# A graph network on one core: the scatters of six steps back ahead of the gathers in GpSimd's step of the message stage

## The chip, the core and the metric

The kernel runs on one core of a Trainium2 chip. The metric is device time in microseconds, the median of three runs. Engines are named as in the profile: PE is TensorE, DVE is VectorE, ACT is ScalarE, POOL is GpSimd; SP only issues transfers.

## What is computed

```
h = relu(layernorm(x))                                  # x: 50000 x 128
msg = relu(concat(h[src], h[dst], w) @ W1 + b1) @ W2 + b2   # 25000 edges, sorted by dst
agg = segment_max(msg, dst), zero where a node has no edge
x = x + relu(concat(h, agg) @ U1 + c1) @ U2 + c2
h = relu(layernorm(x))
y = leaky_relu(normalised segment_sum over edges and self loops of (h @ W) + bias)
x = x + batchnorm(y)
```

## The kernel before, in words

The program has four parts: set-up (0 to about 60 us of the profile), the message stage (about 60 to 920), the graph-convolution stage, and the output stage. The change lies in the message stage alone.

The message stage has EG = 49 steps. Tile i is 512 edges (128 partitions x 4) and two node tiles of 512 rows. Each engine has its own program with a `step(i)`, and semaphores tie them together. `steps(...)` writes the first 8 steps and the last one out, and runs the others in a hardware loop of four steps a pass, since the buffers are rings of four. The work on one tile is spread over several steps (`back(n, ...)` is the tile n steps back):

- POOL, `gather(i)`: eight indirect transfers (L297), 128 rows of x each, fill `xg` for tile i. It waits for `a_ge >= i-3`, which `add_edges` of tile i-4 gives when it has written `xe` (L742), and for two others.
- DVE, in its step i-1: `statistics(i)` (L781) reads what `gather(i)` brought, once all eight have landed; `moments(i)` (L791) follows a few instructions later, behind `finish` of tile i-4.
- ACT, at the same step: `deviations(i)` (L895) needs those moments; behind it come `update_relu` (L890), then `node_h` and `store` of tile i-4, which send `h1n` to `h_d` with two transfers (L883) and `he` to `he_d` (L885).
- POOL, `scatter(i)`: four indirect transfers (L643) put the finished edge rows `he` over their nodes' rows in `h_d`. It waits for the index (`a_pi`), for the rows (`a_he`), and, since it must overwrite the node rows, for the landings of the two `h1n` stores of tile i (`a_h1`).

POOL executes in order, so whatever stands first in its step holds up what follows. `hold` is a wait that also counts a semaphore up. DVE's step runs `normalise(i)`, `add_edges(i-2)`, `add_nodes(i-2)`, `scan_step(i-1)`, `statistics(i+1)`, `place_indices(i+3)`, `finish(i-3)`, `moments(i+1)`, `edge_relu(i-3)`, `statistics1(i-2)`.

Of the kernel before, what the change touches and what calls it, by code (L numbers as in the profile page):

```python
# [51 lines left out]
def gnn_kernel(nc, x, src, dst, w, W1, b1, W2, b2, U1, c1, U2, c2, W, bias, gamma, beta, out):  # L52
# [50 lines left out]
    with ctx:  # L103
# [143 lines left out]
        def hold(eng, signal, value):  # L247

            if not isinstance(value, int) or value > 0:
                eng.wait_ge(signal, value)  # L250
                eng.sem_inc(s_held, 1)  # L251

        def steps(eng, n, step, first=8, last=1):


            assert first % 4 == 0 and (n - last) % 4 == 0
            for i in range(first):
                step(i, i % 4, i // 4)
            with eng.Fori(first // 4, (n - last) // 4) as h:  # L259
                for k in range(4):  # L260
                    step(4 * h + k, k, h)
            for i in range(n - last, n):
                step(i, i % 4, i // 4)

        def back(n, i, k, h):

            return i - n, (k - n) % 4, h + (k - n) // 4

        def there(i):

            return not isinstance(i, int) or 0 <= i < EG

        def fill2(k, h):

            return 2 * h + k // 2
# [15 lines left out]
        def gather(g, i, k, h):  # L291

            hold(g, a_tr, i - 3)
            hold(g, a_ge, i - 3)
            hold(g, a_gi, 2 * i + 2)
            for j in range(2 * J):
                g.indirect_dma_start(  # L297
                    out=xg[k][:, j * D:(j + 1) * D], out_offset=None, in_=x[:, :],
                    in_offset=bass.IndirectOffsetOnAxis(ap=get_idx[k][:, j:j + 1], axis=0),
                    bounds_check=N - 1, oob_is_err=False).then_inc(a_get[k], 16)  # L300
# [97 lines left out]
        with nc.Block() as block:  # L398
            @block.gpsimd
            def _(g):  # L400

                g.memset(dst_a[:, :], N).then_inc(s_blank, 1)
                g.memset(prev_a[:, :], -1).then_inc(s_blank, 1)
                g.memset(next_a[:, :], N).then_inc(s_blank, 1)
                g.memset(src_a[:, :], 0).then_inc(s_blank, 1)
                g.memset(w_a[:, :], 0.0).then_inc(s_blank, 1)

                g.iota(bound_i[:, :], pattern=[[0, 1]], base=G, channel_multiplier=G).then_inc(s_bound, 1)
                g.memset(ident[:, :], 0.0).then_inc(s_id, 1)
                g.wait_ge(s_id, 1)  # L410
                g.affine_select(out=ident[:, :], in_=ident[:, :], compare_op=ALU.not_equal, fill=1.0,
                                base=0, pattern=[[-1, P]], channel_multiplier=1).then_inc(s_id, 1)

                for to, of in zip(sorted_d, (src, dst, w)):
                    g.dma_start(to.rearrange("e o -> (e o)"), of[:]).then_inc(s_seen, 16)
                g.wait_ge(s_seen, 16 * 3)
                g.wait_ge(s_order, 4)
                unsorted = g.value_load(misorders[0:1, 0:1])
                with g.If(unsorted > 0):
                    sort_edges(g)  # L420
                g.sem_inc(s_sorted, 1)
                gather(g, 0, 0, 0)
# [158 lines left out]
        def late_rows(g, table, of, width, landing, signal, indexed):  # L581

            g.wait_ge(s_flag, 4)
            late = g.value_load(any_late[0:1, 0:1])
            with g.If(late > 0):
                with g.Fori(0, EG) as i:
                    g.dma_start(landing[:, :], block_rows(of, i)).then_inc(signal, 16)
                    g.tensor_copy(put_idx[0][:, :], late_t[:, cols(i, J)]).then_inc(indexed, 1)  # L590
                    hold(g, signal, 80 * i + 16)
                    hold(g, indexed, EG + i + 1)
                    for j in range(J):
                        g.indirect_dma_start(
                            out=table[:, :], in_=landing[:, j * width:(j + 1) * width],
                            out_offset=bass.IndirectOffsetOnAxis(ap=put_idx[0][:, j:j + 1], axis=0),
                            in_offset=None, bounds_check=N - 1, oob_is_err=False).then_inc(signal, 16)
                    hold(g, signal, 80 * i + 80)
# [33 lines left out]
        with nc.Block() as block:  # L632
            @block.gpsimd
            def _(g):
                def scatter(i, k, h):
                    hold(g, a_pi, i + 1)
                    hold(g, a_he, i + 1)


                    for d in range(2):  # L640
                        hold(g, a_h1[2 * (k % 2) + d], 16 * fill2(k, h) + 16)
                    for j in range(J):
                        g.indirect_dma_start(  # L643
                            out=h_d[:, :], in_=he[k][:, j * D:(j + 1) * D],
                            out_offset=bass.IndirectOffsetOnAxis(ap=put_idx[k][:, j:j + 1], axis=0),
                            in_offset=None, bounds_check=N - 1, oob_is_err=False).then_inc(a_put[k], 16)

                def step(i, k, h):
                    if not isinstance(i, int) or i > 0:
                        gather(g, i, k, h)  # L650
                    if there(back(6, i, k, h)[0]):
                        scatter(*back(6, i, k, h))
                steps(g, EG, step)
                for i in range(EG - 6, EG):
                    scatter(i, i % 4, i // 4)
                for k in range(4):
                    g.wait_ge(a_put[k], 64 * ((EG + 3 - k) // 4))
                    g.wait_ge(a_lin[k], 16 * ((EG + 3 - k) // 4))
                    g.wait_ge(a_h1[k], 16 * ((EG + 1 - k // 2) // 2))
                late_rows(g, h_d, he_d, D, he[0], a_late, a_pi)  # L660
# [777 lines left out]
```

## Time and profile before

| | |
|---|---|
| median of three runs | 1598.87 us (1597.38 to 1599.94) |
| the profiled execution, its own time | 1591.98 us |
| its span | 1590.4 us |
| POOL busy | 1036.2 us (65%) |
| DVE busy | 1082.5 us (68%) |
| PE busy | 1126.2 us (71%) |
| ACT busy | 942.0 us (59%) |

The span runs from the first to the last instruction on the core. A busy share says how much an engine works, not who is waited for; that is read stage by stage from the times of single instructions.

### The profile page before, as it was taken

The page shows a single profiled execution, that of the slowest core. Times are in us where ns is not written, and L with a number is a line of the kernel's source. Part 1 is how long each engine was busy: PE and PEld are TensorE (multiplying, and loading weights), DVE is VectorE, ACT ScalarE, POOL GpSimd, SP SyncE. Part 2 cuts the span into 40 slices and gives each one's busy share as a digit, 9 for nine tenths or more (in the row PEclk, how much of TensorE's full clock was granted, in tenths as well). Part 3 has the DMA queues.
Part 4 walks back from the last instruction along what each step waited for, and adds up shares of the span by engine and source line. Part 5 has one row for each costly group of instructions (what it writes and reads, how often), then busy time and mean ns, then how long its engine had stood idle before and what let it go on. Part 6 is the DMA issues. An engine that isn't in the chain of part 4 may idle for free. (4 is left out here: it accounts for less than half of the span.)

```text
span 1590.4 us, 27327 instructions
## 1 busy us (share of the span) xinstructions
PE 1126.2 (71%) x4920; PEld 710.9 (45%) x4920; DVE 1082.5 (68%) x4433; ACT 942.0 (59%) x1963; POOL 1036.2 (65%) x1044
## 2 busy tenths in 40 slices
PE   0198888888888887888888548888898565444440
PEld 0054454554554454454554335555666333333330
DVE  1679888888888878888887538888899732322320
ACT  0178877777777777777777525555565444333330
POOL 0657777776767777676774467777877166666665
PEclk9999998898898898899899869999999755555555
DMA  1345655555646656556654369999997699998761
GB/s 42 99 145 180 196 161 183 193 160 197 186 160 193 193 163 196 187 166 188 199 164 165 145 207 359 370 372 366 369 359 256 227 403 405 359 372 301 233 215 41
DMA packets 202381, 360.81 MB, mean 227 GB/s; under 512 B 36274, under 2 KB 40761, under 8 KB 202259
## 3 DMA queue, kind: packets, MB, share of 16 engines
q1 hardware_dynamic: 118119, 210.11, 38.7%
q10 hardware_dynamic: 52714, 93.02, 15.8%
q0 software_dynamic: 31456, 56.81, 12.4%
q14 instruction: 78, 0.64, 0.1%
q8 instruction: 14, 0.23, 0.1%
HBM read 210.06 MB, written 157.81 MB: 231 GB/s over the span
## 5 line engine op out<-in xcount | busy, mean ns | idle before, releaser
L297 POOL DMA_INDIRECT xg<-in_x,get_idx x392 | 403.2, 1029 | 220.3 <-issue 172.9
L1074 POOL DMA_INDIRECT xg<-h_d,get_idx x196 | 234.0, 1194 | 80.5 <-issue 70.2
L1301 POOL DMA_INDIRECT out_x<-hn,put_idx x196 | 190.8, 973 | 132.8 <-issue 98.4
L643 POOL DMA_INDIRECT h_d<-he,put_idx x196 | 194.6, 993 | 93.0 <-issue 53.9
L1373 DVE TENSOR_TENSOR hn<-bank,xg 128x512 f32<-128x512 f32 x49 | 33.9, 691 | 189.5 <-DMA out_x<-hn,put_idx 176.7
L900 ACT ACTIVATE hn<-xn,nb,rs 128x128 f32<-128x128 f32 x392 | 160.5, 485 | 0.0
L872 ACT ACTIVATE h1n<-x1n,nb,rs 128x128 f32<-128x128 f32 x392 | 155.5, 481 | 1.8 <-DVE nb L722 1.8
L1019 PE MATMUL bank<-ident,xg 128*128 128x128 f32 x196 | 50.9, 410 | 135.6 <-ACT hg L900 124.3
L1242 PE MATMUL bank<-ident,xg 128*128 128x128 f32 x392 | 81.4, 290 | 74.0 <-ACT xg L1189 74.0
L1007 PE MATMUL bank<-tn,u1a 128*128 128x512 f32 x196 | 123.0, 760 | 0.0
L1206 ACT ACTIVATE hn<-bank,biasc 128x512 f32<-128x512 f32 x98 | 67.3, 687 | 84.2 <-PE bank L1255 84.2
L972 PE MATMUL bank<-u,zn 128*128 128x128 f32 x784 | 113.5, 288 | 0.0
L1412 PE MATMUL bank<-ident,ze 128*128 128x128 f32 x196 | 52.6, 423 | 78.5 <-DVE hn L1373 66.7
L750 DVE TENSOR_TENSOR x1n<-bank,xn 128x512 f32<-128x512 f32 x98 | 67.5, 690 | 55.4 <-PE bank L972 32.1
L972 PEld LDWEIGHTS bank<-u,zn 128*128 128x128 f32 x784 | 94.8, 191 | 22.2 <-issue 22.2
L1412 PE MATMUL bank<-ident,hs 128*128 128x128 f32 x196 | 52.6, 421 | 73.1 <-ACT hs L1396 70.9
L1242 PEld LDWEIGHTS bank<-ident,xg 128*128 128x128 f32 x392 | 60.6, 195 | 83.8 <-ACT xg L1189 71.2
L1019 PEld LDWEIGHTS bank<-ident,xg 128*128 128x128 f32 x196 | 33.0, 205 | 144.9 <-issue 123.9
L1255 PE MATMUL bank<-tn,wg 128*128 128x512 f32 x196 | 93.1, 598 | 0.2 <-ACT tn L1198 0.2
L1396 ACT ACTIVATE hs<-hd,shift,scale 128x512 f32<-128x512 f32 x36 | 29.2, 812 | 101.0 <-PE bank L1412 50.9
L900 ACT ACTIVATE hg<-xg,nb,rs 128x128 f32<-128x128 f32 x196 | 80.1, 481 | 0.6 <-DVE nb L801 0.5
L785 DVE BATCH_NORM_STATS2 st<-xn 128x6 f32<-128x128 f32 x392 | 79.8, 276 | 0.0
(211 smaller groups left out, 2814.5 us busy)
## 6 DMA issues: line engine op xcount, KB each, us to landing
xn<-in_x SPq DMA_DIRECT2D x98, 256.0 KB, 3.3
x_d<-x1n SPq DMA_DIRECT2D x98, 256.0 KB
h_d<-h1n ACTq DMA_DIRECT2D x98, 256.0 KB, 2.0
h1n<-h_d SPq DMA_DIRECT2D x98, 256.0 KB, 5.7
out_x<-zn ACTq DMA_DIRECT2D x98, 256.0 KB
act_d<-zn ACTq DMA_DIRECT2D x72, 256.0 KB
keepb<-pen_d SPq DMA_DIRECT2D x49, 256.0 KB, 5.4
xe_d<-xe SPq DMA_DIRECT2D x49, 256.0 KB, 4.6
```

The costliest lines, as they stand in the source:

```text
L297: g.indirect_dma_start(out=xg[k][:, j * D:(j + 1) * D], out_offset=None, in_=x[:, :], in_offset=bass.IndirectOffsetOnAxis(ap=get_idx[k][:, ...
L643: g.indirect_dma_start(out=h_d[:, :], in_=he[k][:, j * D:(j + 1) * D], out_offset=bass.IndirectOffsetOnAxis(ap=put_idx[k][:, j:j + 1], axi ...
L872: last = s.activation(h1n[k4][:, row], x1n[k4][:, row], ACT.Relu, bias=nb1[k2][:, m:m + 1], scale=rs1[k2][:, J + m:J + m + 1])
L900: last = s.activation(to[:, j * D:(j + 1) * D], of[:, j * D:(j + 1) * D], ACT.Identity, bias=nb0[k % 2][:, m:m + 1], scale=rs0[k % 2][:, J ...
L972: last = mm(to[:, j * D:(j + 1) * D], of[:, j * P:(j + 1) * P], u2[:, :], start=False, stop=j == J - 1)
L1007: mm((BN, BM)[d][:, :], u1a[:, :], tn[d][:, :], start=True, stop=True).then_inc(a_npre, 1)
L1019: last = tr(BT[n][:, j * P:(j + 1) * P], tile[:, j * D:(j + 1) * D], ident[:, :])
L1074: g.indirect_dma_start(out=xg[k][:, j * D:(j + 1) * D], out_offset=None, in_=h_d[:, :], in_offset=bass.IndirectOffsetOnAxis(ap=get_idx[k][ ...
L1242: mm(to, xg[k][:, row], ident[:, :], start=True, stop=False)
L1255: mm(BN[d][:, :], wg[:, :], tn[d][:, :], start=True, stop=True).then_inc(b_nw, 1)
L1301: g.indirect_dma_start(out=out[:, :], in_=hn[k][:, j * D:(j + 1) * D], out_offset=bass.IndirectOffsetOnAxis(ap=put_idx[k][:, j:j + 1], axi ...
L1412: last = tr(bank[(3 * k + n) % 6][:, j * D:(j + 1) * D], oy[n][k % 2][:, j * P:(j + 1) * P], ident[:, :])
```

## The change

In POOL's step, `scatter(i-6)` now comes ahead of `gather(i)`. The same instructions are issued, on the same tiles; no other engine's program changes.

```diff
                 def step(i, k, h):
+                    if there(back(6, i, k, h)[0]):
+                        scatter(*back(6, i, k, h))
                     if not isinstance(i, int) or i > 0:
                         gather(g, i, k, h)
-                    if there(back(6, i, k, h)[0]):
-                        scatter(*back(6, i, k, h))
                 steps(g, EG, step)
```

On POOL, at the first two steps that have a scatter (steps 6 and 7, written out ahead of the loop), the order differs as follows; `a_h10` to `a_h13` are the four semaphores of `a_h1`, and the waits stand with the instruction that they hold.

```order
+L643 DMA h_d<-he0,put_idx0 50000x128 [waits a_pi,a_he,a_h10,a_h11]
+L643 DMA h_d<-he0,put_idx0 50000x128 x3
 L297 DMA xg2<-in_x,get_idx2 128x128 [waits a_tr,a_ge,a_gi]
 L297 DMA xg2<-in_x,get_idx2 128x128 x7
-L643 DMA h_d<-he0,put_idx0 50000x128 [waits a_pi,a_he,a_h10,a_h11]
-L643 DMA h_d<-he0,put_idx0 50000x128 x3
+L643 DMA h_d<-he1,put_idx1 50000x128 [waits a_pi,a_he,a_h12,a_h13]
+L643 DMA h_d<-he1,put_idx1 50000x128 x3
 L297 DMA xg3<-in_x,get_idx3 128x128 [waits a_tr,a_ge,a_gi]
 L297 DMA xg3<-in_x,get_idx3 128x128 x7
```

The scatter of tile 0, which stood behind the gather of tile 6, now stands ahead of it, and so does that of tile 1 with the gather of tile 7.

On POOL, at the beginning of the loop's body, the rows before were these:

```order
 L250 ISA [waits a_tr,a_ge]
 L297 DMA xg0<-in_x,get_idx0 128x128 [waits a_gi]
 L297 DMA xg0<-in_x,get_idx0 128x128 x7
 L250 REGISTER_ALU
-L250 ISA [waits a_pi,a_he]
-L643 DMA h_d<-he2,put_idx2 50000x128 [waits a_h10,a_h11]
-L643 DMA h_d<-he2,put_idx2 50000x128 x3
```

and of the changed kernel these stand there:

```order
+L250 ISA [waits a_pi,a_he]
+L643 DMA h_d<-he2,put_idx2 50000x128 [waits a_h10,a_h11]
+L643 DMA h_d<-he2,put_idx2 50000x128 x3
+L250 REGISTER_ALU
 L250 ISA [waits a_tr,a_ge]
 L297 DMA xg0<-in_x,get_idx0 128x128 [waits a_gi]
 L297 DMA xg0<-in_x,get_idx0 128x128 x7
```

The eight gathers into `xg0` now come behind the waits on `a_pi`, `a_he` and `a_h1` as well as behind their own. The other three steps of the body read alike.

## Rows read from the trace of the kernel before

**Rows 1.** The page: span, and section 1, busy us (share), instructions.
```profile
span 1590.4 us, 27327 instructions
PE 1126.2 (71%) x4920; PEld 710.9 (45%) x4920; DVE 1082.5 (68%) x4433; ACT 942.0 (59%) x1963; POOL 1036.2 (65%) x1044
```

**Rows 2.** Windows: length, busy us per engine, PEclk, DMA share, GB/s.
```profile
100.00:142.00 42.00, 37.79 (x169) 21.44 (x166) 40.69 (x224) 35.07 (x81) 27.48 (x27) 1.00 0.62 190
210.00:850.00 640.00, 543.19 (x2171) 320.69 (x2169) 531.71 (x2910) 499.23 (x1160) 458.11 (x453) 0.90 0.57 182
```

**Rows 3.** Timeline of POOL: start us, us, instruction, [idle before].
```profile
512.17 1.04 POOL L297 DMA_INDIRECT xg<-in_x,get_idx  x1 [1.61 <-issue]
...
521.40 1.01 POOL L297 DMA_INDIRECT xg<-in_x,get_idx  x1 [0.30 <-issue]
522.71 1.01 POOL L643 DMA_INDIRECT h_d<-he,put_idx  x1 [0.30 <-issue]
...
526.61 0.98 POOL L643 DMA_INDIRECT h_d<-he,put_idx  x1 [0.30 <-issue]
530.79 1.04 POOL L297 DMA_INDIRECT xg<-in_x,get_idx  x1 [3.21 <-issue]
```

**Rows 4.** Who waited for the gathers (line L297), whole span.
```profile
who waited for it (us, times):
  DVE st L781: 0.2, 1
```

**Rows 5.** Timeline of ACT and its queue, two steps.
```profile
512.05 0.34 ACTq L883 DMA_DIRECT2D h_d<-h1n  x1
...
541.08 0.32 ACT L895 ACTIVATE sd<-mv,eps_col 128x16 f32<-128x16 f32 x1
542.37 0.69 ACT L890 ACTIVATE zr<-bank,c1c 128x512 f32<-128x512 f32 x1 [0.97 <-PE bank L991]
...
546.30 0.34 ACTq L883 DMA_DIRECT2D h_d<-h1n  x1
```

**Rows 6.** Timeline of DVE, the same steps and the next.
```profile
529.02 0.68 DVE L742 TENSOR_TENSOR xe<-bank,xg 128x512 f32<-128x512 f32 x1
532.52 1.62 DVE L781 BATCH_NORM_STATS2 st<-xg 128x6 f32<-128x128 f32 x8
537.73 1.16 DVE L791 BATCH_NORM_AGGREGATE mv<-st 128x2 f32<-128x6 f32 x16
...
566.23 1.62 DVE L781 BATCH_NORM_STATS2 st<-xg 128x6 f32<-128x128 f32 x8
```

**Rows 7.** Timeline at the stage's end, ACT's queue and POOL.
```profile
853.36 0.34 ACTq L883 DMA_DIRECT2D h_d<-h1n  x1
857.03 0.98 POOL L643 DMA_INDIRECT h_d<-he,put_idx  x1 [5.07 <-DMA h_d<-h1n]
870.40 0.34 ACTq L883 DMA_DIRECT2D h_d<-h1n  x1
873.31 1.02 POOL L643 DMA_INDIRECT h_d<-he,put_idx  x1 [11.45 <-DMA h_d<-h1n]
```

**Rows 8.** Line L643 (the scatters), whole span: issue to landing.
```profile
DMA to landing us min/median/max: 2.2/2.3/3.5
```

**Rows 9.** Line L687 (SP's loads of keepb), whole span: issue to landing.
```profile
DMA to landing us min/median/max: 3.2/5.4/6.8
```

**Rows 10.** Timeline at the stage's beginning, ACT and DVE.
```profile
172.60 0.34 ACTq L883 DMA_DIRECT2D h_d<-h1n  x1
190.95 1.62 DVE L781 BATCH_NORM_STATS2 st<-xg 128x6 f32<-128x128 f32 x8
196.19 1.16 DVE L791 BATCH_NORM_AGGREGATE mv<-st 128x2 f32<-128x6 f32 x16
199.61 0.32 ACT L895 ACTIVATE sd<-mv,eps_col 128x16 f32<-128x16 f32 x1
```

**Rows 11.** Timeline of PE: ahead of its transposes, and its next four matmuls.
```profile
128.27 1.88 PE L1007 MATMUL bank<-tn,u1a 128*128 128x512 f32 x4
...
515.66 1.11 PE L1019 MATMUL bank<-ident,xg 128*128 128x128 f32 x4 [2.50 <-ACT hg L900]
517.41 2.62 PE L1007 MATMUL bank<-tn,u1a 128*128 128x512 f32 x4
```

## The prediction

> **What bounds the kernel now.** I read the page first, and it only says that no engine is full: PE 71%, DVE 68%, POOL 65% [rows 1]. So I went to the one stage that the edit touches. Between 210 and 850 us DVE is busy 83% of the time, PE 85%, POOL 72% (531.71, 543.19 and 458.11 of 640), and TensorE's granted clock averages 0.90 of full speed, where it was 1.00 between 100 and 142 us [rows 2]. The `statistics` of two steps apart start at 532.52 and 566.23 [rows 6], and the stores of two steps apart at 512.05 and 546.30 [rows 5]. That is 33.7 and 34.25 for two steps; I take 17.0 us for one, and the profile has 43 steps with a scatter in them.
>
> Next, who waits for POOL. It issues a gather each 1.3 us: the first and the eighth start 9.2 us apart (512.17, 521.40), and four scatters take 5.2 us (522.71 to 526.61 is three spacings, 1.3 each). That makes 15.6 us of work in a step of 17.0. The rest is idle ahead of a gather (1.61 and 3.21 us) [rows 3]. The idle ends when `xe` is written: it is done at 529.70 and the gather starts at 530.79, 1.1 us later [rows 3, 6]. And what waits for the gathers in turn? In the whole span, DVE waited for them once, 0.2 us [rows 4]. So POOL sets nothing now: it is held up by DVE, and nobody is held up by it. The step is set between ACT and PE: PE sits idle 2.50 us ahead of its transposes for ACT's `hg`, each step [rows 11].
>
> **What the change does.** It removes and adds no instruction. It moves four issues (5.2 us) ahead of eight, and with them the scatter's waits. On POOL only the eight gathers stand behind those waits, and behind the gathers stands DVE's `statistics`. No other queue is passed: all twelve are on POOL's own.
>
> The question is which of the two is ready first. A scatter in step i needs the second `h1n` store of tile i-6. Call the start of that store's issue D. How long after D a waiting scatter starts is seen at the stage's end, where POOL waits for exactly this: 857.03 - 853.36 = 3.7 us, and 873.31 - 870.40 = 2.9 us [rows 7]. In the steady steps D is 512.05, so the scatter could start at 515.0 or a little later. It starts at 522.71 now, behind the gathers, and had long been ready. The gather of the same step is free at 512.17, which is ahead of the scatter. So the new order makes the gathers wait, first for a store that lands after they could have gone, and then for 5.2 us of scatters: they start at D + 2.9 + 5.2 = D + 8.1, that is 520.2 instead of 512.17, 8 us later.
>
> **Does the lateness reach anybody?** The eighth gather is issued 9.2 us behind the first, at D + 17.3. Its landing is not in the trace as such. The nearest row is the scatters' (the same kind of transfer, the same size, the same queue): 2.2 to 3.5 us, median 2.3 [rows 8]. From above, the slowest loads of the stage's inputs take 5.4 us in the median [rows 9]. Now the gathers' last issues would fall at D + 16 to D + 17.3, and the next step's `h1n` stores go out just there (17 us after D), so I take the upper end of the scatters' row, 3.5 us, and keep 2.2 and 5.4 for the range. Landed: D + 20.8 (from 19.5 to 22.7).
>
> The Trainium skill, page "DMA: Bandwidth & Descriptors", section "Anatomy of one DMA — SWDGE (gpsimd) path", fits 2.0 us plus bytes over 436 GB/s, 2.15 us for 64 KB. By that figure the gathers would land at D + 19.5, my lower bound; the trace's median of 2.3 us is close to it.
>
> `statistics` of that tile starts at 532.52, D + 20.5, in one step, and in another at 566.23 against a D of 546.30, D + 19.9 [rows 5, 6]. So it would start 0.3 to 0.9 us late. It is not on the path: the moments end at 538.89 (537.73 + 1.16) and ACT takes them up at 541.08, because it is busy until then [rows 5, 6]. That is 2.2 us of cover. A second cover lies behind: the next ACT instruction but one, `zr`, sits idle 0.97 us for PE [rows 5]. The lateness of 0.3 to 0.9 disappears in the first cover. What DVE does behind `statistics` moves by as much, and it has 17% idle time to move in. If the first cover were gone, 0.9 us would be paid once in two steps, because the loop closes over two: statistics, moments, `sd`, the stores, scatter, gather, and the statistics two steps on.
>
> **The beginning of the stage.** There the steps are less regular. The tightest that I find is that of D = 172.60: the eighth gather lands at 172.60 + 20.8 = 193.4, `statistics` starts at 190.95 now, so it is 2.45 us late; moments end at 197.35 and are taken up at 199.61, a cover of 2.26 [rows 10]. Left over: 0.2 us, once. With the upper bounds (3.7 and 5.4) it is 2.45 + 0.8 + 1.9 - 2.26 = 2.9 us. At the stage's end nothing changes: POOL already waits for the stores there, 5.07 us ahead of the first such scatter and 11.45 ahead of the second [rows 7], and the last six scatters are behind the last gather in both orders.
>
> **The sum.** 43 steps x 0, plus 0.2 us at the beginning: 1591.98 + 0.2 = 1592.2 for the profiled execution. That execution ran 6.9 us below the median of the runs; put on the median, 1598.87 + 0.2 = 1599.1.
>
> **Rival 1, slower: the gathers become the last thing that DVE waits for.** If the eighth gather lands later than the two covers allow, the loop over two steps binds, and each later step waits. Place: DVE's wait ahead of L781. It decides from: landing + start delay. Now 20.5 + 2.2 = 22.7 after D (in the other step 19.9 + 2.2 = 22.1) is the latest harmless landing, and with `zr`'s 0.97 it is 23.1 to 23.7. With both upper bounds the landing is at D + 3.7 + 5.2 + 9.2 + 5.4 = D + 23.5. Against a mean limit of 22.4 that is 1.1 us over, for 21 rounds of two steps: 23 us. With `zr`'s cover it is 0.1 over, 2 us. So its price is 2 to 23 us, in the middle about 12: 1611. For it speaks that the last gathers move from a quiet time to one in which ACT's stores run, against it that both bounds have to be near their ends.
>
> The Trainium skill has a rule on this side: the same page, section "SWDGE vs HWDGE vs iDMA", says that each DMA engine goes round-robin between its queues, so a gather's packets are served in turn with those of a store. No row here shows how much a gather is slowed by it; by that rule the landing would go towards the upper bound.
>
> **Rival 2, faster: TensorE's clock comes back.** Four matmuls of line L1007 take 1.88 us at 128 us and 2.62 us at 517 us, behind idle time of PE [rows 11], in a stretch with the clock at 1.00 and one with 0.90 [rows 2]. If the shifted work made PE's idle time fall elsewhere and kept the clock at the upper level of 2.4 GHz, 0.74 us a step would be gained: 43 x 0.74 = 32 us, 1567. POOL's 15.6 us a step would still allow it. Against it: PE's idle time is ended by ACT, and neither changes its order. A part of it (a third of the steps) would be 11 us, 1588.
>
> **Rival 3: nothing is delayed at all.** With the lower landing (2.2) `statistics` waits in no step (D + 19.5 against 19.9), and the time is that of before, 1599. It can't be told from the forecast by time.
>
> **How the numbers follow.** The forecast with rival 3 gets 0.61: three terms of the sum would have to be off together to break the cover. Rival 1 gets 0.25, rival 2 gets 0.14. A measurement of this kernel tells about 0.2% (3.2 us) from no change. A small part of rival 1 lies below that and is set off by what the forecast's own spread puts above it, so: faster 0.14, same 0.61, slower 0.25. The range goes down to 1593, which leaves most of rival 2 out, and up to 1615, a third beyond the middle of rival 1.
>
> **What the changed profile would show.** POOL idles ahead of its first scatter, some 1.5 us, released by a landing of `h1n`, and no longer ahead of a gather. The eight gathers follow the scatters at 0.3 us. DVE shows a new idle ahead of L781, below 1 us, released by the gathers' landing. `sd` on ACT shows no wait for moments, and step time stays at 17.0 us. The prediction is wrong if `sd` (L895) waits for L791 in the loop, if DVE's idle ahead of L781 is over 2 us, or if the granted clock between 210 and 850 us differs from 0.90.

## The result, and the profile after

| | before | changed |
|---|---|---|
| median | 1597.89 us (1592.15 to 1599.94, 8 runs) | 1603.81 us (1600.67 to 1608.02, 8 runs) |
| ratio | | 1.0048, 95% interval 1.0028 to 1.0067 |
| span of the profiled execution | 1590.4 us | 1599.1 us |

The two medians differ by 5.9 us. The ratio with its interval says 0.48%, which is 7.7 us of the median of before (4.5 to 10.7), and the text goes by it. The forecast was no change, 1599.1 us; the range of 1593 to 1615 holds the time. What the forecast took for likeliest, no change, did not happen: the time moved to Rival 1's side.

The page of the changed kernel, answering [rows 1]:

```profile
span 1599.1 us, 27327 instructions
PE 1135.4 (71%) x4920; PEld 706.6 (44%) x4920; DVE 1078.5 (67%) x4433; ACT 943.6 (59%) x1963; POOL 1044.8 (65%) x1044
```

The engines do the same work. Next POOL's timeline of the changed kernel, with ACT's store ahead of it and DVE's statistics behind it (three views of the same step, each engine's own):

```profile
517.33 0.34 ACTq L883 DMA_DIRECT2D h_d<-h1n  x1
```
```profile
520.78 1.01 POOL L643 DMA_INDIRECT h_d<-he,put_idx  x1 [1.85 <-DMA h_d<-h1n]
...
525.96 1.04 POOL L297 DMA_INDIRECT xg<-in_x,get_idx  x1 [0.30 <-issue]
...
535.12 0.99 POOL L297 DMA_INDIRECT xg<-in_x,get_idx  x1 [0.30 <-DMA h_d<-h1n]
```
```profile
538.80 1.62 DVE L781 BATCH_NORM_STATS2 st<-xg 128x6 f32<-128x128 f32 x8
```

POOL's idle has gone from the gather to the scatter, as foreseen, and is ended by the landing of `h1n`. From the store's issue (D = 517.33) the scatter starts after 3.45 us, the first gather 5.2 us later, the eighth 9.2 us after that, D + 17.8. The waits from 100 to 925 us (engine, line, releaser: us in total, times, longest) show who feels it; [rows 4] had 0.2 us, once:

```profile
PE bank L1019 <- ACT hg L900: 105.5, 40, 3.7
POOL h_d L643 <- DMA h_d<-h1n: 104.0, 44, 13.2
...
DVE st L781 <- DMA xg<-in_x,get_idx: 64.1, 31, 4.2
...
ACT sd L895 <- DVE mv L791: 4.9, 7, 1.5
...
ACT hg L900 <- DVE nb L801: 1.1, 2, 0.6
```

DVE now waits for gathers in 31 steps, 2.1 us each. Yet the stage has grown by some 10 us in the two profiled executions and not by 64. The last two rows are where it gets through. The same view of the kernel before has 1.3 us, once, for `sd` behind L791, and no row at all for `hg` waiting for `nb`.

Those two waits for `nb` stand in two steps, tiles 12 and 32. This is the first, in the order of time, from DVE's and ACT's and PE's timelines of the changed kernel:

```profile
241.64 1.00 POOL L297 DMA_INDIRECT xg<-in_x,get_idx  x1 [0.30 <-issue]
...
246.56 1.64 DVE L781 BATCH_NORM_STATS2 st<-xg 128x6 f32<-128x128 f32 x8 [3.00 <-DMA xg<-in_x,get_idx]
...
252.78 0.31 ACT L895 ACTIVATE sd<-mv,eps_col 128x16 f32<-128x16 f32 x1 [0.22 <-DVE mv L791]
...
255.53 0.91 DVE L764 BATCH_NORM_AGGREGATE mv<-st 128x2 f32<-128x6 f32 x12 [0.16 <-DVE st L760]
...
259.69 0.25 DVE L798 RECIPROCAL rs<-sd 128x16 f32<-128x16 f32 x1 [3.25 <-issue]
260.08 0.17 DVE L801 SCALAR_TENSOR_TENSOR nb<-mv,rs 128x12 f32<-128x12 f32 x1
260.36 1.65 ACT L900 ACTIVATE hg<-xg,nb,rs 128x128 f32<-128x128 f32 x4 [0.44 <-DVE nb L801]
...
262.25 1.11 PE L1019 MATMUL bank<-ident,xg 128*128 128x128 f32 x4 [3.43 <-ACT hg L900]
```

The eighth gather is issued at 241.64 and DVE goes on at 246.56, 4.9 us later, having waited 3.00. It then works with hardly a pause to 256.44 and stands still for 3.25 us ahead of L798, with nothing that it waits for in the profile. This happens at tiles 12, 16, 20, ..., where DVE's loop of four steps ends a pass and jumps back (not at tile 44, where the loop ends). The kernel before has it too, at tile 12 and at the last jump:

```profile
254.38 0.25 DVE L798 RECIPROCAL rs<-sd 128x16 f32<-128x16 f32 x1 [2.47 <-issue]
...
732.36 0.25 DVE L798 RECIPROCAL rs<-sd 128x16 f32<-128x16 f32 x1 [2.63 <-issue]
```

So at this place DVE has no spare time to take up a delay in, `nb` comes 0.44 us late for ACT, and PE stands idle 3.43 us ahead of its transposes instead of 2.88. The late gather is not the whole of it: the standstill itself is 0.78 us longer than the 2.47 us of before. With 2.47 us `nb` would have come some 0.3 us in time (an estimate: 0.78 less 0.44).

What follows costs more than the 0.44 us. PE's transposes of tiles 12, 13 and 22 before, and of 13 and 22 after (tile 12's is the last row above):

```profile
260.07 1.11 PE L1019 MATMUL bank<-ident,xg 128*128 128x128 f32 x4 [2.88 <-ACT hg L900]
276.87 1.11 PE L1019 MATMUL bank<-ident,xg 128*128 128x128 f32 x4 [2.50 <-ACT hg L900]
...
430.45 1.11 PE L1019 MATMUL bank<-ident,xg 128*128 128x128 f32 x4 [2.62 <-ACT hg L900]
```
```profile
280.51 0.66 PE L1019 MATMUL bank<-ident,xg 128*128 128x128 f32 x4 [2.50 <-ACT hg L900]
...
435.52 1.11 PE L1019 MATMUL bank<-ident,xg 128*128 128x128 f32 x4 [2.58 <-ACT hg L900]
```

The step from tile 12 to 13 takes 18.3 us instead of 16.8, and tile 12 to 22 takes 173.3 instead of 170.4. The windows of 3 us from there on (the last three columns are the granted clock, the DMA share, GB/s) show where the time goes. Before, then after:

```profile
260.00:263.00 3.00, 2.93 (x10) 2.40 (x11) 3.00 (x17) 2.30 (x6) 2.39 (x3) 0.52 0.97 356
263.00:266.00 3.00, 3.00 (x8) 1.08 (x7) 2.70 (x27) 2.83 (x7) 2.09 (x4) 1.00 0.64 154
```
```profile
262.00:265.00 3.00, 2.75 (x10) 2.24 (x11) 3.00 (x8) 2.30 (x7) 2.39 (x3) 0.50 0.42 121
265.00:268.00 3.00, 3.00 (x5) 0.63 (x3) 2.80 (x18) 2.69 (x7) 2.08 (x4) 0.50 1.03 379
```

TensorE is granted its lower level, 1.2 GHz, in every step behind its idle time. Here that lasted some 3 us before and lasts some 6 us after (e9 below shows that this does not follow from the longer idle time alone). Then the low stretch lies at another place in the step (the transposes of tile 13 take 0.66 us, at the full clock, and the four matmuls behind them 3.20 instead of 2.55), and the steps need some nine tiles to settle into their old pattern. Tile 32 shows the same: the stretch from tile 31 to 40 takes 157.2 us against 154.0. With the 0.7 us by which the step into tile 12 is longer, the two episodes make 3.6 + 3.2 = 6.8 us. Between them, tiles 22 to 31, the two kernels differ by 0.2 us in nine steps, though DVE waits for gathers there as well.

### The profile page after: what moved, and what is told of

It is laid out like the page before. It is cut to its first block and busy times, and to the rows that moved or that the text cites. A ratio compares the mean times of both kernels' runs of the same rounds, so it can differ in the third digit from the quotient of the medians.

```text
span 1599.1 us, 27327 instructions
## 1 busy us (share of the span) xinstructions
PE 1135.4 (71%) x4920; PEld 706.6 (44%) x4920; DVE 1078.5 (67%) x4433; ACT 943.6 (59%) x1963; POOL 1044.8 (65%) x1044
## 5 line engine op out<-in xcount | busy, mean ns | idle before, releaser
L297 POOL DMA_INDIRECT xg<-in_x,get_idx x392 | 396.8, 1012 | 171.7 <-issue 120.3
L643 POOL DMA_INDIRECT h_d<-he,put_idx x196 | 198.3, 1012 | 153.0 <-DMA h_d<-h1n 104.0
L1074 POOL DMA_INDIRECT xg<-h_d,get_idx x196 | 245.2, 1251 | 68.2 <-issue 59.6
L1301 POOL DMA_INDIRECT out_x<-hn,put_idx x196 | 190.8, 974 | 132.7 <-issue 104.2
L1019 PE MATMUL bank<-ident,xg 128*128 128x128 f32 x196 | 44.2, 367 | 136.8 <-ACT hg L900 125.4
L1007 PE MATMUL bank<-tn,u1a 128*128 128x512 f32 x196 | 139.2, 852 | 0.0
L1242 PE MATMUL bank<-ident,xg 128*128 128x128 f32 x392 | 82.0, 292 | 72.8 <-ACT xg L1189 72.8
L781 DVE BATCH_NORM_STATS2 st<-xg 128x6 f32<-128x128 f32 x392 | 80.3, 278 | 64.5 <-DMA xg<-in_x,get_idx 64.3
L1242 PEld LDWEIGHTS bank<-ident,xg 128*128 128x128 f32 x392 | 61.3, 197 | 82.0 <-ACT xg L1189 71.0
L1019 PEld LDWEIGHTS bank<-ident,xg 128*128 128x128 f32 x196 | 28.3, 180 | 146.1 <-issue 125.1
```

The source lines that it names most:

```text
L297: g.indirect_dma_start(out=xg[k][:, j * D:(j + 1) * D], out_offset=None, in_=x[:, :], in_offset=bass.IndirectOffsetOnAxis(ap=get_idx[k][:, ...
L643: g.indirect_dma_start(out=h_d[:, :], in_=he[k][:, j * D:(j + 1) * D], out_offset=bass.IndirectOffsetOnAxis(ap=put_idx[k][:, j:j + 1], axi ...
L781: v.bn_stats(st0[k2][:, j, :], xg[k][:, j * D:(j + 1) * D])
L1007: mm((BN, BM)[d][:, :], u1a[:, :], tn[d][:, :], start=True, stop=True).then_inc(a_npre, 1)
L1074: g.indirect_dma_start(out=xg[k][:, j * D:(j + 1) * D], out_offset=None, in_=h_d[:, :], in_offset=bass.IndirectOffsetOnAxis(ap=get_idx[k][ ...
L1242: mm(to, xg[k][:, row], ident[:, :], start=True, stop=False)
```

## The experiments

Each was timed in five rounds against the kernel before, on the same chip; a ratio is to that kernel. What changes is in POOL's `step` unless another place is given.

**e1, the old order at DVE's jump only.** From the changed kernel:

```diff
+                    scatter_first = isinstance(i, int) or k != 0
-                    if there(back(6, i, k, h)[0]):
+                    if scatter_first and there(back(6, i, k, h)[0]):
                         scatter(*back(6, i, k, h))
                     if not isinstance(i, int) or i > 0:
                         gather(g, i, k, h)
+                    if not scatter_first and there(back(6, i, k, h)[0]):
+                        scatter(*back(6, i, k, h))
```

> The changed order, but in the loop's first step of four (tiles 12, 16, ..., whose statistics DVE takes right before its own loop jumps back) the gathers stand ahead of the scatters as before. Theory A (late gathers cost time only where DVE's jump back of 2.6 us follows; there nb is late, ACT and PE wait, and TensorE's clock pattern needs some ten steps to settle again): no step of over 18 us after the stage's start, DVE still waits ahead of L781 in the other steps, and of the 7.7 us that the changed kernel is slower only the start's 3 to 4 us are left. Theory B (each late gather costs a little, wherever it stands): three quarters stay, about 6 us. Theory C (the two places where the order changes ahead of the loop do it all): 7 to 8 us stay.

**e2, its control.** The same with `k != 2`.

> The control for the run before: the old order in the loop's third step of four instead. Theory A: as slow as the changed kernel, 7 to 10 us over before, with steps of over 18 us behind tiles whose number divides by four. Theory B: about 6 us, as the run before. Theory C: 7 to 8 us.

Measured: e1 1.0007 (0.9994 to 1.0021), e2 1.0037 (1.0024 to 1.0051). One step in four is given back in either, and by their ratios they differ by 4.8 us. In e1, DVE still waits for the gathers, 29 times:

```profile
DVE st L784 <- DMA xg<-in_x,get_idx: 48.5, 29, 3.7
```

and no `hg` waits for `nb` in the loop, and no step behind tile 4 takes 18 us. In e2:

```profile
DVE st L784 <- DMA xg<-in_x,get_idx: 55.1, 25, 4.2
...
ACT hg L903 <- DVE nb L804: 0.6, 1, 0.6
```

one step has it (tile 12, after a wait of 3.27 us and a standstill of 3.32), with an 18.5 and an 18.0 us step. Theory B expected e1 at 6 us; it has 1.1 us, 3.4 at most. Theory C falls as well.

**e3, half of the gathers ahead.** Gathers 0 to 3, scatters, gathers 4 to 7, with the gather's waits ahead of the first half.

> Four gathers, then the four scatters, then the other four gathers: every scatter still leads half of its step's gathers, but the eighth gather is issued some 5 us earlier than in the changed kernel, since only 9 us of issues follow the landing of the stores. Theories A and B: DVE's idle ahead of L781 is below 5 us in all (64.3 in the changed kernel), and the time is that of before within 2 us. A rival D (the scatters' packets being in the queue ahead of gathers slow the landing itself, or POOL's new wait on the stores costs by itself): half or more of the 7.7 us stays.

Measured: 1.0011 (0.9997 to 1.0024), and

```profile
DVE st L784 <- DMA xg<-in_x,get_idx: 6.7, 5, 4.1
```

Of this 4.1 us is the first step with a scatter, tile 6. The scatters' place ahead of gathers is harmless by itself; rival D falls.

**e4 and e11, the start and the loop apart.** e4: `if isinstance(i, int) and i < 8` puts the scatter first, else the gather. e11: the scatter is first only where `not isinstance(i, int) or i > 7`.

> The new order in steps 6 and 7 alone, the old one from step 8 on. Theory A: DVE waits 4 us once for the gathers of tile 6, ACT waits for its moments 1.5 us, and the time is 2 to 4 us over before, most of it as longer steps up to tile 12. Theory B: below 1 us. Theory C: 7 to 8 us.

> The old order in steps 6 and 7, the changed one from step 8 on. The part of the 7.7 us that comes from the loop: the changed kernel less what the new order in steps 6 and 7 alone cost (1.9 us, 0.2 to 3.7), so 5 to 7 us over before by theory A; 7 to 8 by a theory in which the start costs nothing.

Measured: e4 1.0012 (1.0001 to 1.0023), 1.9 us, with one wait of DVE of 4.1 us; e11 1.0014 (1.0000 to 1.0029), 2.2 us. The second is a miss, 5 to 7 us were expected. Its profiled execution shows waits as long as ever,

```profile
DVE st L784 <- DMA xg<-in_x,get_idx: 66.0, 34, 3.3
```

but at no jump longer than 3.08 us, and no `nb` comes late. In the changed kernel, e2 and e11, ahead of a jump, waits of 3.00, 3.15 and 3.27 us were followed by a late `nb`, waits of 3.01 (e2) and 3.08 were not, and no shorter one was. DVE's wait alone does not part the two groups; the standstill behind it does. It was 3.25, 3.25 and 3.32 us where `nb` came late, and 2.40 and 2.50 us where it did not. e11's:

```profile
671.22 0.25 DVE L801 RECIPROCAL rs<-sd 128x16 f32<-128x16 f32 x1 [2.50 <-issue]
```

So the changed order brings DVE close to the edge in many steps, and a long standstill takes it over in a few. Whether the lateness makes the standstill longer, or the two meet by chance, is not shown. The same profile speaks against Theory B: from tile 12 to tile 48 PE takes 614.3 us in e11, 614.1 in e1 and 614.0 in the kernel before, although DVE waits for gathers in most steps of the first two; in the changed kernel it is 620.5.

**e9 and e10, DVE late without any late gather.** GpSimd's order as before; in DVE's `step`, ahead of `statistics`:

```diff
+                    if (isinstance(i, int) and i == 0) or (not isinstance(i, int) and k == 3):
+                        if not isinstance(i, int):
+                            dve.wait_ge(s_extra, 14 * h - 14)
+                        for tile in (same_a, local_a, ..., now_a, deg_a):      # 14 unused tiles
+                            v.memset(tile[:, :], 0.0).then_inc(s_extra, 1)
```

with `k == 3` in e9 (its next step begins behind the jump), `k == 1` in e10.

> GpSimd's order as before; no gather is late. Instead DVE writes 14 unused tiles, some 3 us of work, ahead of its statistics in the last step of its loop's body, right before it jumps back, in nine passes. Theory A says that it is DVE's lateness at this place that costs, not the gathers as such: as in the changed kernel, nb is late, ACT's hg waits, steps of over 18 us appear, and the kernel is at least the changed one's 6 us a run slower, more (10 to 25 us) since here it is late in each pass. If the late gathers cost in another way (transfers in each other's way), this costs nothing beyond 1 or 2 us.

> The same 3 us of work in DVE's second step of four, with no jump behind it. Theory A: the covers (2.2 us ahead of sd, 0.97 ahead of zr, and no jump) take nearly all of it: within 4 us of before, and at least 5 us faster than the run with the work in the last step. If DVE's lateness costs alike anywhere, both are alike.

Measured: e9 1.0173 (1.0156 to 1.0191), 28 us; e10 1.0025 (1.0013 to 1.0037), 4.0 us. A memset takes 0.27 us, so 3.8 us of work were put into each of the nine passes (and into step 0 of both). In e9 eight of the nine stand ahead of a jump and cost 3.5 us each; in e10 it is 0.4 us a pass. The waits, e9 then e10:

```profile
ACT sd L902 <- DVE mv L792: 16.3, 18, 1.3
ACT hg L907 <- DVE nb L802: 7.2, 8, 1.7
```
```profile
ACT sd L902 <- DVE mv L792: 14.4, 15, 2.6
```

ACT waits for the moments alike in both; `nb` is late in e9 alone. The ninth time, ahead of tile 44, the loop ends and does not jump, and the step into that tile takes 17.5 us (17.4 before) where the eight others take 20.3 to 20.7. So the place is what costs, and no late transfer is needed for it.

The size does not carry over to the changed kernel, since the added instructions brought a second standstill behind each jump, ahead of L806, 1.7 to 1.9 us in e9 and 2.0 to 2.3 in e10; no other run has it. e9 at tile 12 and PE at tile 44, then two windows behind the idle time:

```profile
263.52 0.25 DVE L799 RECIPROCAL rs<-sd 128x16 f32<-128x16 f32 x1 [3.44 <-issue]
266.02 1.12 DVE L806 TENSOR_SCALAR xg<-xg,mv,rs 128x128 f32<-128x128 f32 x4 [1.94 <-issue]
267.27 1.11 PE L1026 MATMUL bank<-ident,xg 128*128 128x128 f32 x4 [5.88 <-DVE xg L806]
...
837.94 1.11 PE L1026 MATMUL bank<-ident,xg 128*128 128x128 f32 x4 [2.87 <-ACT hg L907]
```
```profile
267.00:270.00 3.00, 2.73 (x10) 2.22 (x11) 3.00 (x5) 1.11 (x3) 1.04 (x1) 0.50 0.07 18
270.00:273.00 3.00, 3.00 (x8) 1.02 (x7) 3.00 (x17) 3.00 (x7) 2.23 (x3) 0.88 1.00 375
```

In e9 PE's idle of 5.6 to 5.9 us at the jumps is ended by DVE's own `xg`, not by `hg`, and it is most of the loss. And behind 5.88 us of idle the low clock was shorter (0.50, then 0.88) than behind the 3.43 us of the changed kernel (0.50, 0.50), with no long step behind it. So a longer idle time does not by itself make the low stretch longer; what sets its length is open. In e10 the second standstill reached PE once, at tile 12 (3.96 us idle), and an episode followed, with a step of 18.2 us and 173.2 us from tile 12 to 22; that part of its 4.0 us is not the lateness at the other place.

**e5 and e6, DVE's loop of eight steps.** `steps(dve, EG, step, last=5)` becomes a loop with eight steps in its body, first 8, last 9; e5 on the changed kernel, e6 on the one before.

> The changed order on GpSimd, and DVE's loop in the message stage has eight steps in its body instead of four, so DVE jumps back half as often (ahead of tiles 16, 24 and 32, not of 12, 20, 28). Theory A (a late gather costs time only ahead of such a jump): the long steps at tile 12 are gone, at most one pair of long steps is left, and the kernel is 3 to 6 us over before, 4 of them at the stage's start. Theory B (each late gather costs a little): as slow as the changed kernel, 8 us.

> The order of before with DVE's body of eight steps. It shows what the body alone does: a pass of four steps takes 68.3 us with a jump and would take some 68.0 without, so at most 2 us faster; same within 0.2%.

Measured: e5 1.0028 (1.0014 to 1.0041), 4.5 us; e6 1.0006 (0.9991 to 1.0021). Both as expected in time. But e5's profile has its long steps (19.2, 18.3, 18.5 us) between tiles 5 and 10, where there is no jump. DVE waited 6.07 us for the gathers of tile 6 and 4.76 us for those of tile 8, and `sd` on ACT then waited 3.39 and 2.46 us: gathers as late as that cost without a jump, the way that Rival 1 had in mind. The profile supports the theory only in what it lacks: after tile 11 no step is over 17.5 us. e6 told something else. Its tiles 4 to 12 take 136.4 us with no gather late in them, against 132.7 in the profiled execution before and 136.1 in the changed one. So those 3.4 us at the start, which look like the gathers' doing, can't be put down to them from one execution each; e4's 1.9 us can.

**e7 and e8, the stores on another queue.** The three stores of `h1n` and `he` of a tile are issued by SP, behind its load of `wrow`, not by ACT:

```diff
+                    if there(back(5, i, k, h)[0]):         # SP's step
+                        store_h(*back(5, i, k, h))
...
                         node_h(*back(3, i, k, h))          # ACT's step
-                        store(*back(3, i, k, h))
```

e7 with GpSimd's order of before, e8 with the changed one.

> The order of before, with the message stage's three stores of h1n and he issued by SP instead of ACT. ACT's idle of 1.5 us ahead of its bias step (L922 in the kernel before) should go, PE's idle of 2.5 us ahead of its transposes should shrink with it, and the step falls from 17.0 us towards 15.6, where POOL is full: 1540 to 1580 us if the step is set between ACT and PE as the profile says; no change if not.

> The same move of the stores with the changed order on GpSimd. The loop over two steps (stores, scatters, gathers, statistics, moments, stores) takes 20.2 to 22 us plus 10 to 12, so it can't go below 16 us a step. Theory A's loop then binds in every step: DVE waits for the gathers and ACT for the moments throughout, and this kernel is 10 us or more behind the one with the old order, more than the 7.7 us of now. If lateness costs only at DVE's jumps, it stays at 8 us or less.

Measured: e7 0.9674 (0.9651 to 0.9696), 1544.27 us, 52 us faster than before; e8 0.9947 (0.9930 to 0.9965), 1588.16 us. In this faster kernel the changed order costs 44 us. The windows from 210 to 850 us, e7 then e8, to set beside [rows 2]:

```profile
210.00:850.00 640.00, 553.52 (x2322) 321.85 (x2320) 552.31 (x3045) 524.50 (x1232) 482.53 (x467) 0.93 0.58 189
```
```profile
210.00:850.00 640.00, 547.02 (x2182) 322.27 (x2180) 525.61 (x2897) 498.87 (x1168) 469.14 (x453) 0.88 0.57 183
```

e7 gets more instructions done in the same time, at a granted clock of 0.93 instead of 0.90. ACT's idle ahead of its bias step, 51.2 us in 41 steps of the kernel before, is gone from the waits, and PE waits for `hg` only 54.2 us against 104.3. The waits of the stage, e7 then e8:

```profile
ACT sd L898 <- DVE mv L805: 71.4, 38, 4.5
...
DVE st L795 <- DMA xg<-in_x,get_idx: 36.4, 21, 3.7
```
```profile
ACT sd L898 <- DVE mv L805: 90.4, 38, 7.4
...
DVE st L795 <- DMA xg<-in_x,get_idx: 61.1, 16, 6.5
```

In both, ACT waits for moments in nearly every step: the cover that the kernel before has is used up. With the changed order ACT waits 19 us longer for the moments and DVE 25 us longer for the gathers, and the clock is lower (0.88 against 0.93). That late gathers reach ACT directly here is argued from these rows; no run separates the waits from the clock.

**e12, e7 with DVE's loop of eight.**

> The kernel with the stores on SP and the old order on GpSimd, 52 us faster than before, with DVE's body of eight steps too. Its steps of 19 us come once in four, where DVE jumps back and hg waits for nb up to 3.3 us. If the jump is what makes them, half of them go, some 4 passes x 3 us: 1530 to 1540 us. If not, 1544.

Measured: 0.9681 (0.9660 to 0.9702), 1547.93 us: no gain over e7, a miss. `hg` waits for `nb` 8.5 us instead of 20.7, but ACT waits for the moments 84.0 us instead of 71.4. Halving the jumps does not shorten that kernel. e7 remains the fastest.

## Why the prediction was right or wrong

- **The new order makes the gathers wait for a store and for the scatters.** Right in kind and near in size: from D to the scatter 3.45 us (2.9 was taken, 3.7 was the bound), 5.2 and 9.2 us behind it.
- **Landing 3.5 us behind the eighth issue, so DVE is 0.3 to 0.9 us late.** Mis-sized. Where DVE waited, the statistics started 2.5 to 5.4 us behind the start of the eighth gather, 4.9 at tile 12, and the wait was 2.1 us on average. The rule that each DMA engine takes its queues in turn (the Trainium skill, "DMA: Bandwidth & Descriptors", section "SWDGE vs HWDGE vs iDMA") pointed to this side, and the trace is in keeping with it: the scatters' landings, too, went from a median of 2.3 us [rows 8] to 3.6. It is not shown as the cause, since no run here changes the other queues alone.
- **It disappears in 2.2 us ahead of `sd` and 0.97 us ahead of `zr`.** Mostly right: 64 us of DVE's waits leave 4.9 us ahead of `sd`, and tiles 22 to 31 run as before. Yet all three signs of being wrong that the prediction named are there: `sd` waits for L791 in the loop (5 times, 0.83 us at most), DVE's idle ahead of L781 is over 2 us, and the clock between 210 and 850 us is 0.89.
- **"What DVE does behind `statistics` moves by as much, and it has 17% idle time to move in."** This is the step that failed. The 17% is a mean. Ahead of the jump DVE has none, the standstill of 2.4 to 3.3 us behind the jump is part of what looked idle, and its next result, `nb`, has some 3 us of cover and no more, less when the standstill is long. That is a second way from the gathers to ACT that the sum left out. e1 and e2 show it by time, the changed kernel's rows at tiles 12 and 32 by its path, and e9 and e10 that DVE's lateness at this place is enough.
- **What a delay costs.** The prediction paid a left-over once, at its own size. Here 0.44 us of waiting was followed by a loss of 3.6 us, with a longer stretch at TensorE's lower clock and the steps' new pattern behind it. It priced the clock only as a rival for a gain.
- **Rival 1** had the right place, DVE's wait ahead of L781, and its closing point (22.1 to 22.7 us) was not wrong. But its mechanism, the loop over two steps binding in each, did not bind in the regular steps: those in between are not longer. In e8, where cover is short, the waits look like that mechanism. **Rival 2** did not occur; the clock went from 0.90 to 0.89 in the mean.
- **The start, 0.2 us.** Measured by e4 at 1.9 us (0.2 to 3.7). DVE waited 4.2 us for tile 6, a tile that the prediction didn't work out.
- **The sum.** Episodes 6.8 and start 1.9 make 8.7 us against 7.7 (4.5 to 10.7). The 6.8 is from one execution, so that the sum comes out is in part luck. Open is how many episodes other runs have, what makes the standstill long in them, and why the start and the loop apart (1.9 and 2.2 us) are less than both together; their intervals touch, and e11's profiled execution had no episode.

## What to carry to other kernels

Before a wait is declared hidden, follow every consumer behind it, and read its spare time at the place, not from a busy share: a step of a hardware loop that ends in a jump has less than the others. A small delay ahead of TensorE can cost several times itself, as at tile 12 (0.44 us, then 3.6), but need not: e9's idle times of over 5 us were not followed by a long step. And an order that does little harm in a kernel with slack (here 8 us) can cost most of a later gain (44 of 52 us); test it again when the bound moves.

## What the runs showed of the hardware

- DVE stands still each time that its loop jumps back: 2.36 to 2.70 us in the kernel before, 2.38 to 3.25 in the changed one, 3.39 to 3.44 in e9. With 14 more instructions in the body (e9, e10) a second standstill of 1.7 to 2.3 us comes a few instructions later. POOL and ACT show nothing of that length at theirs in the regular steps.
- The granted clock falls behind PE's idle time in each step. With 2.88 us idle it was low (0.52) for one window of 3 us, with 3.43 us idle for two (0.50, 0.50), and with 5.88 us idle in e9 for little more than one (0.50, 0.88).
- The moving of three transfer issues a step from ACT to SP was worth 3.3%, though they occupy ACT's queue for 0.34 us each.
